# A first feed-forward tile of half height, and the second half of the last one taken beside another tile

### What is the reference?

```python
kv = einsum('bhil,bhjl->bijhl', ctx, ctx)          # per head, 8 x 8 pairs
y = irfft(rfft(kv, 2 * L) * rfft(ssm_kernel, 2 * L))[..., :L]
o = einsum('bijhl,bhil->bjhl', y + kv * D, layernorm(x))
x = x + o
gate, up = split(layernorm(x) @ w_gate_up.T)       # 512 -> 2 * 2048
x = x + (silu(gate) * up) @ w_down.T               # 2048 -> 512
```

### What was edited?

A pass takes one or two steps. The first 8 passes take step 0 alone (256 rows). Then come steps 1 and 2, 3 and 4, 5 and 6, two at a time. Step 7 takes the weights' second half in passes of its own right behind the passes of steps 5 and 6 with the same weights, and then their first half in four last passes. LAG is 5. Pairs of weight loads go from 24 to 28. GpSimd computes the low part of `a` in place of VectorE, weights are stored from ScalarE's queue, rows move by batch (four transfers of 32 rows for one of 128), and within a slot the order of the pieces is another.

```diff
-    LAG = TILE_HEADS + 1
-    SLOTS = UNITS + LAG
+    PASSES = []
+    for first, steps in enumerate(((0,), (1, 2), (3, 4), (5, 6))):
+        for g in range(GROUPS):
+            PASSES.append((first * GROUPS + g, steps))
+            if first == 3 and g >= GROUPS // 2:
+                PASSES.append((first * GROUPS + g, (7,)))
+    PASSES += [(4 * GROUPS + g, (7,)) for g in range(GROUPS // 2)]
+    LOADS = PASSES[-1][0] + 1
+    LAG = STEP_HEADS + 1
+    SLOTS = len(PASSES) + LAG
...
+        def columns(p):
+            return len(PASSES[p][1]) * STEP
...
+        def multiplied_in(s):
+            return head_of(s) if s != LAG - 1 else None
+        def held_in(s):
+            return head_of(s - 1) if s == LAG else None
...
-                    sp.dma_start(cnat[:, bb, :], rows(ctx, n, bb)).then_inc(c_loaded[bb], 16)
+                    for b in range(BLOCK_BATCHES):
+                        sp.dma_start(batch_of(cnat[:, bb, :], b), batch_rows(ctx, n, bb, b)).then_inc(c_loaded[bb], 16)
...
+                if pass_of(s) is not None and first_of[PASSES[p][0]] == p:
+                    load_down(PASSES[p][0])
+                    load_gate_up(PASSES[p][0] + 1)
...
             def pair_products(g):
                 n, k = divmod(g, STEP_HEADS)
                 wait(pool, y_ready, (g - 1) * LB)
+                wait(pool, multiplied, 3 * (g - 1))
...
+            def split_a(p, c):
+                pool.wait_ge(a_hi, CHUNKS * p + c + 1)
+                hi, lo = (part[:, c * TILE:c * TILE + columns(p)] for part in a_part[p % 2])
+                nc.gpsimd.tensor_tensor(lo, a_full[:, c, 0:columns(p)], hi.bitcast(F32),
+                                        ALU.subtract).then_inc(a_split, 1)
...
                         ins = nc.tensor.matmul(
-                            ps[:, UP_BANK if up else GATE_BANK, :], w_gu[u % 2][a][:, at:at + P],
-                            hT[b][:, (t % 2 * LB + j) * TILE:(t % 2 * LB + j + 1) * TILE],
+                            ps[:, UP_BANK if up else GATE_BANK, 0:columns(p)], w_gu[w % 2][a][:, at:at + P],
+                            hT_cols(b, steps[0], 0, columns(p))[:, j, :],
                             start=j == 0 and n == 0, stop=j == LB - 1 and n == 2)
```

More of the change, by code:

```diff
@@ L25, in xattn_ffn @@
     BB = B // BLOCK_BATCHES
+    STEP = BB * P
     TILE_STEPS = 2
[L27 to L30, removed]
+    TILE = TILE_STEPS * STEP
     DIAG = HD // 2
@@ L44, in xattn_ffn @@
     WNAT = 4
-    ACC_TILES = 3
-    UNITS = TILES * GROUPS
-    LAG = TILE_HEADS + 1
-    SLOTS = UNITS + LAG
-    assert (LB, STEPS, BB, TILES, DIAG, GROUPS) == (4, 8, 2, 4, 4, 8)
-    PARTS = ((0, 0), (0, 1), (1, 0))
+    ACC_STEPS = 6
+    ROW_INC = 16 * BLOCK_BATCHES
+    assert (LB, STEPS, BB, DIAG, GROUPS) == (4, 8, 2, 4, 8)
+    PARTS = ((0, 0), (0, 1), (1, 0))
+    PASSES = []
[8 more added lines that the diff above has]
+    SLOTS = len(PASSES) + LAG
+    first_of = {w: min(p for p, (v, _) in enumerate(PASSES) if v == w) for w in range(LOADS)}
+    last_of = {w: max(p for p, (v, _) in enumerate(PASSES) if v == w) for w in range(LOADS)}
+    begin = {n: min(p for p, (_, steps) in enumerate(PASSES) if n in steps) for n in range(STEPS)}
+    end = {n: max(p for p, (_, steps) in enumerate(PASSES) if n in steps) for n in range(STEPS)}
+    blocks_to = [BB * sum(len(steps) for _, steps in PASSES[:p]) for p in range(len(PASSES) + 1)]
     KROW = PAD + L + 1
@@ L154, in wait, with batch_rows, batch_of, acc_of @@
                 eng.wait_ge(semaphore, value)
[L156 to L160, removed]
+        def batch_rows(dram, n, bb, b):
+            return dram[bb * BLOCK_BATCHES + b, n * STEP_ROWS:(n + 1) * STEP_ROWS, :]
+        def batch_of(block, b):
+            return block[b * STEP_ROWS:(b + 1) * STEP_ROWS, :]
+        def acc_of(n, bb):
+            at = (n % ACC_STEPS * BB + bb) * L
             return acc[:, at:at + L]
-        def acc_of(n, bb):
-            return acc_at(n // TILE_STEPS, n % TILE_STEPS * BB + bb)
         def bank3(b, inner):
@@ L170, in head_view, with hT_cols, block_at, pass_of @@
             return t[:, :].rearrange("p (a h w) -> p a h w", h=STEP_HEADS, w=width)[:, :, k, :]
+        def hT_cols(part, n, at, count):
+            half, odd = divmod(n + 1, TILE_STEPS)
+            v = hT[part][:, half % 2 * (LB * TILE):(half % 2 + 1) * (LB * TILE)].rearrange("p (k t) -> p k t", k=LB)
+            return v[:, :, odd * STEP + at:odd * STEP + at + count]
         def hT_of(part, n, bb):
[L173 to L176, removed]
+            return hT_cols(part, n, bb * P, P)
+        def columns(p):
+            return len(PASSES[p][1]) * STEP
+        def block_at(p, place):
+            if len(PASSES[p][1]) == TILE_STEPS:
+                return place
+            return {0: 0, 2: 1}.get(place)
         def head_of(s):
             return s if s < H else None
-        def unit_of(s):
-            return s - LAG if 0 <= s - LAG < UNITS else None
+        def pass_of(s):
+            return s - LAG if 0 <= s - LAG < len(PASSES) else None
         def query_of(s):
@@ L194, in post_of, with hidden_of @@
             return s // STEP_HEADS - 1 if s % STEP_HEADS == 0 and 0 < s <= H else None
+        def hidden_of(s):
+            n = post_of(s - 2) if s - 2 < LAG - 1 else None
+            return n if n is not None else post_of(s - 1) if s - 1 >= LAG - 1 else None
         def context_of(s):
@@ L204, in averaged @@
             return n if s % STEP_HEADS == 1 and n < STEPS else None
+        def multiplied_in(s):
+            return head_of(s) if s != LAG - 1 else None
+        def held_in(s):
+            return head_of(s - 1) if s == LAG else None
         def prepared(s, place):
-            if s in (STEP_HEADS - 1, 2 * STEP_HEADS - 1):
-                return [(0, 2 * (s // STEP_HEADS) + e) for e in range(2)] if place == 1 else []
+            if s in (LAG - 3, LAG - 2):
+                return [(0, 2 * (s - LAG + 3) + e) for e in range(2)] if place == 2 else []
             u = s - LAG
@@ L220, in xattn_ffn @@
         for s in range(SLOTS):
+            late = pass_of(s - 1) is None
+            if context_of(s) is not None and late:
+                t_order += [("c", context_of(s), bb) for bb in range(BB)]
+            if hidden_of(s) is not None:
+                t_order += [("h", hidden_of(s), bb) for bb in range(BB)]
             t_order += [("w",) + gu for gu in prepared(s, 0)]
@@ L223, in xattn_ffn @@
                 t_order += [("o", post_of(s), bb) for bb in range(BB)]
+            t_order += [("w",) + gu for gu in prepared(s, 1)]
+            if context_of(s) is not None and not late:
+                t_order += [("c", context_of(s), bb) for bb in range(BB)]
             if query_of(s) is not None:
                 t_order += [("q", query_of(s), bb) for bb in range(BB)]
-            t_order += [("w",) + gu for gu in prepared(s, 1)]
-            if context_of(s) is not None:
-                t_order += [("c", context_of(s), bb) for bb in range(BB)]
             t_order += [("w",) + gu for gu in prepared(s, 2)]
-            if post_of(s) is not None:
-                t_order += [("h", post_of(s), bb) for bb in range(BB)]
         t_at = {key: i for i, key in enumerate(t_order)}
@@ L265, in load_rows @@
                         sp.wait_ge(t_ready, t_done("c", n - 1, bb))
-                    sp.dma_start(cnat[:, bb, :], rows(ctx, n, bb)).then_inc(c_loaded[bb], 16)
-                t = n // TILE_STEPS
-                if t >= ACC_TILES:
-                    sp.wait_ge(stored, 16 * TILE_BLOCKS * (t - ACC_TILES + 1))
+                    for b in range(BLOCK_BATCHES):
+                        sp.dma_start(batch_of(cnat[:, bb, :], b), batch_rows(ctx, n, bb, b)).then_inc(c_loaded[bb], 16)
+                if n >= ACC_STEPS:
+                    sp.wait_ge(stored, ROW_INC * BB * (n - ACC_STEPS + 1))
                 wait(sp, x_stats, n * BB)
                 for bb in range(BB):
-                    sp.dma_start(acc_of(n, bb), rows(x, n, bb)).then_inc(x_loaded[bb], 16)
+                    for b in range(BLOCK_BATCHES):
+                        sp.dma_start(batch_of(acc_of(n, bb), b), batch_rows(x, n, bb, b)).then_inc(x_loaded[bb], 16)
             def load_toep(g):
@@ L302, in load_gate_up @@
[L302 to L327, removed]
+            def load_gate_up(w):
+                if w < GROUPS or w >= LOADS:
+                    return
+                sp.wait_ge(gu_kept[w % 2], 32 * (GROUPS // 2))
+                sp.wait_ge(up_ready, CHUNKS * (last_of[w - 2] + 1))
+                for part in range(2):
+                    sp.dma_start(w_gu[w % 2][part][:, :].bitcast(F32),
+                                 gu_dram[w % GROUPS, part].bitcast(F32)).then_inc(gu_loaded[w % 2], 16)
@@ new lines, in load_down, with store_step @@
+            def load_down(w):
+                if w < GROUPS or w >= LOADS:
+                    return
+                sp.wait_ge(d_kept[w % 2], 32 * (GROUPS // 2))
```

(251 more changed lines are left out.)

42 lines of the change are left out of this document (14 added, 28 removed).

### Where does the old version spend its time?

The page is one execution under the profiler, slowest core; times in us unless marked ns, Lnnn a source line. Parts: engine busy times, 40 slices in busy tenths (PEclk is TensorE's granted clock), DMA queues, the critical chain, the costliest instruction groups (busy, mean ns, idle before and its releaser), DMA issues.

```text
span 803.8 us, 8907 instructions
## 1 busy us (share of the span) xinstructions
PE 748.7 (93%) x3392; PEld 604.7 (75%) x3392; DVE 440.9 (55%) x578; ACT 229.0 (28%) x642; POOL 107.8 (13%) x90
## 2 busy tenths in 40 slices
PE   3869789999999999999999999999999999999994
PEld 2657577877878878887788787887788878888883
DVE  2788864477555675546665576546554543333332
ACT  2545343432333422332223312332222111111110
POOL 3334211011101112110121112110010000000000
PEclk9998899999999999999999999999999999999998
DMA  3320535566356646546443445543443345445511
GB/s 115 115 102 30 208 130 186 209 220 233 137 216 231 218 168 227 210 165 206 178 160 127 140 150 191 203 170 157 170 171 150 131 190 183 183 180 228 220 53 52
DMA packets 42617, 134.94 MB, mean 168 GB/s; under 512 B 3600, under 2 KB 11792, under 8 KB 34384
## 3 DMA queue, kind: packets, MB, share of 16 engines
q1 hardware_dynamic: 42216, 133.79, 45.4%
q10 hardware_dynamic: 360, 0.59, 0.2%
HBM read 104.92 MB, written 29.44 MB: 167 GB/s over the span
## 4 chain that ended last, share of the span: by engine, by line
PE 75%; DVE 13%; ACT 4%; issue 3%; DMA 3%; POOL 0%; ACTq 0%; DVEq 0%
PE ps L729 38%; PE ps L747 18%; PE ps L711 15%; PE ps L675 5%; DVE oT L534 3%; DVE prod L512 2%; DMA toep<-kpad 2%; DVE xn L563 1%; DVE a_full L602 1%; DVE stats L580 1%; DVE prod L516 1%; DVE gu_lo L595 1%; DMA kpad<-prod 1%; ACT ysb L413 1%; DVE a_lo L569 1%
## 5 line engine op out<-in xcount | busy, mean ns | idle before, releaser
L729 PE MATMUL ps<-hT_hi,gu_hi 128*128 128x512 f32 x512 | 209.3, 409 | 2.8 <-DVE hT_lo L590 2.8
L729 PE MATMUL ps<-hT_hi,gu_lo 128*128 128x512 f32 x512 | 200.0, 391 | 0.0
L729 PE MATMUL ps<-hT_lo,gu_hi 128*128 128x512 f32 x512 | 199.6, 390 | 0.0
L609 DVE TENSOR_TENSOR acc<-ps,acc 128x512 f32<-128x512 f32 x128 | 88.1, 688 | 197.7 <-PE ps L747 197.5
L711 PE MATMUL ps<-kv,toep 128*128 128x288 f32 x640 | 176.8, 423 | 12.3 <-DMA toep<-kpad 6.9
L711 PEld LDWEIGHTS ps<-kv,toep 128*128 128x128 f32 x640 | 122.4, 197 | 53.7 <-ACT ysb L415 15.6
L382 POOL TENSOR_TENSOR kv<-cT 128x1024 f32<-128x1024 f32 x32 | 66.4, 2075 | 357.6 <-PE ps L711 244.8
L729 PEld LDWEIGHTS ps<-hT_hi,gu_hi 128*128 128x128 f32 x512 | 96.2, 188 | 23.6 <-DVE hT_lo L590 3.7
L729 PEld LDWEIGHTS ps<-hT_hi,gu_lo 128*128 128x128 f32 x512 | 96.1, 188 | 20.6
L729 PEld LDWEIGHTS ps<-hT_lo,gu_hi 128*128 128x128 f32 x512 | 96.3, 188 | 20.3
L463 ACT ACTIVATE a_hi<-a_full 128x512 fp32r<-128x512 f32 x64 | 40.5, 633 | 225.8 <-DVE a_full L602 225.8
(11 more groups left out here) (48 smaller groups left out, 510.3 us busy)
## 6 DMA issues: line engine op xcount, KB each, us to landing
gu_hi<-gu_parts SPq DMA_DIRECT2D x24, 1024.0 KB, 7.2
gu_lo<-gu_parts SPq DMA_DIRECT2D x24, 1024.0 KB, 9.5
d_hi<-d_parts SPq DMA_DIRECT2D x24, 512.0 KB, 3.5
d_lo<-d_parts SPq DMA_DIRECT2D x24, 512.0 KB, 4.5
toep<-kpad SPq DMA_DIRECT2D x32, 256.0 KB, 3.7
wnat<-in_L_ffn_w_gate_up SPq DMA_DIRECT2D x32, 256.0 KB, 3.9
gu_parts<-gu_hi SPq DMA_DIRECT2D x8, 1024.0 KB, 5.3
gu_parts<-gu_lo SPq DMA_DIRECT2D x8, 1024.0 KB, 7.4
```

Source lines behind the costliest of these rows:

```text
L609: nc.vector.tensor_tensor(to, ps[:, D_BANK + i % 2, :], to, ALU.add).then_inc(added, 1)
L729: ins = nc.tensor.matmul(ps[:, UP_BANK if up else GATE_BANK, :], w_gu[u % 2][a][:, at:at + P], hT[b][:, (t % 2 * LB + j) * TILE:(t % 2 * L ...
```

### What were the times without the change?

| | us |
|---|---|
| Time, median of three runs | 809.02 |
| Profiled execution, time | 805.97 |
| Its span | 803.8 |
| TensorE busy, share of the span | 748.7, 93% |
| VectorE busy | 440.9, 55% |
| GpSimd busy | 107.8, 13% |
| TensorE busy from 20 to 70 us (granted clock 0.93) | 39.40 of 50 |
| TensorE busy from 70 to 110 us (granted clock 0.91) | 33.70 of 40 |
| TensorE busy from 300 to 600 us (granted clock 1.00) | 298.4 of 300 |
| TensorE busy from 780 to 804 us | 12.18 of 24 |

### What was predicted before the run?

TensorE was taken to bound the kernel wherever both parts run together, but not where the change acts. From 809 us, 20 saved by starting earlier and charges of 5, 4, 3 and 1 gave 802 us, range 787 to 819.

### Faster or slower?

The kernel now needs 2.8% less time.

| | before | after |
|---|---|---|
| Time, median, us | 809.46 | 786.21 (785.4 to 787.04, 4 runs) |
| Ratio to before, 95% interval | | 0.972 (0.9688 to 0.9751) |
| Profiled execution: time, its span, us | 805.97, 803.8 | 785.52, 783.7 |
| TensorE busy, us | 748.7 | 749.0 |
| TensorE idle in the span, us | 55.1 | 34.7 |

What follows compares the result with a forecast made beforehand.

Steps and rivals of the forecast that it cites:

- splitting the rows by batch: Moving rows in transfers of one batch each, counted as nothing.
- The early start: First gate matmul starts once step 0's rows are transposed, 39 us earlier; about 20 us of TensorE idle time goes.
- my 61.5: Forecast start of the first gate matmul, in us: rows transposed by about 60.6, then evacuation and rounding.
- the lower clock: Lower granted clock while the heads run alone, until the first gate matmul at 100.68 us; no size given.
- the crowded first slots: First slot's added VectorE work, some 17 us beside 9 us of TensorE work, and weight preparation: 5 us charged.
- 256-column matmuls: Steps 0 and 7: 768 matmuls in place of 384, weight loads nearly hidden; 4 us charged.
- The strongest way to the other side: Weight loads limit 256-column matmuls to 0.17 to 0.19 us: 45 us more, about 845 us; chance of slower overall 0.26.
- reloading weights in the last four passes: Last four passes: 9 us of TensorE work each, 3 MB of weights landing in about 10 us; 3 us charged.
- The last low part of `a` (a_lo): At the end, the last a_lo has less work ahead of it; 1 us charged.
- my sum: Whole kernel: 809 - 20 + 5 + 4 + 3 + 1 = 802 us.
- a_lo on GpSimd: Moving the low part of `a` to GpSimd, counted as nothing.

### Why was the prediction wrong?

**The main cause of the gain was counted as nothing.** The prediction said that splitting the rows by batch (four transfers of 32 rows for one of 4 x 32) would be worth nothing, and gave no reason. With that edit alone the kernel before fell from 807.48 to 796.11 us; with that edit alone taken back, the kernel after rose from 786.21 to 814.0 us. So of the 23 us some 11 belong to the transfers alone and some 10 to the rest (the other 2 are the difference between the two timings of the kernel before, 809.46 and 807.48 us), and the rest is a gain only with them: with whole blocks it is a loss of 6.5 us (807.48 to 814.0).

**Why the form of a transfer matters.** A block of 4 batches x 32 rows drains at a DMA share of 0.25 to 0.27 and about 100 GB/s, as much as 4 of the 16 engines make; one of 2 x 32 rows at 0.13 and about 50 GB/s, as much as 2; and the kernel with rows moved in such pairs took 887.91 us. The Trainium skill, page "DMA: Bandwidth & Descriptors", section "Why a DMA increments its semaphore by 16 and not by 1", states the rule: a transfer goes over the largest number of engines, at most 16, that divides the slowest dimension of both access patterns. The shares agree: 4 and 2 of 16, while one batch's 32 rows divide by 16, and single batches reached a share of 0.94. The Trainium skill says there too, same page and section, that on hardware queues (these are, hardware_dynamic in the profile) a transfer takes the lowest-numbered engines; no run here tells one engine from another. It would fit what the runs do show, that transfers issued behind whole blocks land late: with the blocks whole, raw weights issued at 115.05 us landed 17.04 us later, against 4.0 us with single batches.

**It stood in the profile before.** The issuing engine waited 9.1 us for the last store, and from 794 to 802 us the DMA share was 0.25 to 0.28 with nothing else running. I read the tail only up to the last addition and took the 10.1 us behind it for something fixed. They fell to 3.9 us. TensorE's first waits, for context rows and for the convolution's Toeplitz matrices (toep), were of the same kind. Before (us in total, times, longest):

```profile
PE ps L675 <- DMA cnat<-in_ctx: 9.7, 2, 6.7
PE ps L711 <- DMA toep<-kpad: 6.9, 2, 4.2
```

With the rows moved by batch and nothing else changed there is no wait for toep left; the one on kv that it had hidden comes out:

```profile
PE ps L688 <- DMA cnat<-in_ctx: 5.8, 2, 4.5
PE ps L724 <- POOL kv L396: 3.4, 1, 3.4
```

**The early start was oversized.** I forecast 20 us of idle time saved and 5 charged. That much idle time was not there: from 20 to 110 us TensorE was idle for 16.9 us in all before (50 less 39.40, 40 less 33.70), and it is idle for 8.4 after. The first gate matmul moved from 100.68 to 57.10 us, further than my 61.5; 6.5 us of that are the transfers' (94.15 us with them alone). With the feed-forward passes put back from 5 to 9 slots behind the convolution's heads, the kernel after took 795.35 us, so the early start is worth 9 to 10 us, not 15. And it is not all idle time: TensorE was busy 754.0 us there and 749.0 with the early start, since the mean granted clock was 0.84 from 60 to 110 us, against 1.00. I had named the lower clock and given it no term. The 5 us charged for the crowded first slots were too many, as far as idle time shows them: from 57.10 to 110 us TensorE is idle for 2.7 us in all.

**The charges.** Steps 0 and 7 take 256-column matmuls, 768 in place of 384 of 512 columns, and 4 us for them was about right: they stand 0.12 us apart, so 768 x 0.12 - 384 x 0.227 = 5 us. The strongest way to the other side, that weight loads of 0.17 to 0.19 us would limit them, did not come. The 3 us for reloading weights in the last four passes were too few: TensorE waited 7.2 us for gu_lo, the low part of the gate and up weights, 5.1 once and 2.1 once. The chain of the kernel after says why for the first:

```profile
731.84 0.31 SPq L360
...
733.66 0.37 SPq L353
...
734.63 0.38 SPq L344
...
735.05 9.64 DMA gu_lo<-gu_parts
```

The stores of the rows just finished (L360) stand ahead of the weight loads (L353, L344) on the same queue, so the load starts about 4 us after the pass before it, and then needs the 9.6 us that I had reckoned with. The second load had no stores ahead of it and took 10.1 us. The first of the later matmuls also stand 0.21 us apart after that 5.14 us wait, for 13 of them, with the granted clock at 0.58 from 744 to 746 us: 1.2 us more. The last low part of `a` (a_lo) cost a wait of 1.8 us for 0.8, the 1 us I had charged.

**Two errors that hid each other.** With transfers by batch on both sides, the rest of the change is worth 796.11 - 786.21 = 9.9 us, where my sum had 7; that it came so near is luck. The early start gives 9.1 of it; the charges did come, but something paid for them. The kernel after with the passes at 9 slots, against the kernel before with rows by batch, shows what: neither has the early start, and both have the transfers. TensorE is busy 5.4 us longer (754.0 for 748.6) and waits 9.1 us longer for gu_lo and the last a_lo (8.1 + 1.8 for 0.8), but from 20 to 730 us it is idle for 16.9 us in place of 29.2. Its waits for VectorE's results fall from 24.7 to 5.5 us in all, while those for ScalarE's rise from 5.6 to 8.5. Whether that is a_lo on GpSimd, which takes work off VectorE and which I had counted as nothing, the new order within a slot or the weights stored from ScalarE's queue was not tried and stays open.

### What carries over to other kernels?

Read a DMA's share of the engines while nothing else runs, as in the tail of a kernel: here a steady quarter went with transfers of four batches, an eighth with two, and the shape of the transfer, not its size, was what to change. Count such a transfer not by its own wait alone but by what is queued behind it: here one edit was worth 11 us in the kernel before and 28 us in the kernel after, whose DMA is busier beside the rows (a share of 0.86 from 60 to 200 us, where the kernel before has 0.32 up to 110 us and 0.57 from there to 200). And when a tail or a head looks fixed, look for the wait that ends it before leaving it out of the sum.

### What did the runs show of the hardware that I had not expected?

Halving a transfer made it slower: 4 x 32 rows drained at about 100 GB/s, 2 x 32 rows at about 50. Slow transfers also held the engine that issues them: an issue of rows of x took 0.42 us at the median in the kernel after, and 2.52 us, 11.86 at the longest, with 2 x 32 rows. Weight loads recorded at 0.19 us do not hold 256-column matmuls above 0.12 us. After TensorE had been idle from about 126 us on for raw weights, in the kernel after with whole blocks, the granted clock was at its lower level, 1.2 GHz, when work came back (GpSimd's time stands ahead of the clock):

```profile
130.00:132.00 2.00, 0.00 (x0) 0.00 (x0) 0.00 (x0) 0.00 (x0) 0.00 (x0) 0.50 0.82 253
132.00:134.00 2.00, 1.86 (x9) 1.84 (x10) 0.08 (x1) 0.60 (x1) 0.00 (x0) 0.50 0.28 101
```

So this wait for a transfer was paid a second time by the matmuls behind it, as the one of 5.14 us in the kernel after was; behind that kernel's wait of 2.09 us the matmuls stood 0.12 us apart again.
